# Batch 0's scan and norms in two halves of the tokens, the second half placed beside the first unit's first two products

## The edit

Batch 0's tokens are cut in two halves of 512. The first half goes through row sums, decay, scan, residual, second norm, transposes and gain in the prelude. The second half's first two scans come at the end of the prelude; the rest of its chain is put into the loop of steps, between the matmuls of steps 1 to 3 (P2 and P1 of unit 0), and P6 waits for it. A scan of the second half begins from the first half's last column. The row sums are computed twice over 64 rows, so that the high and the low part of the decay lie in rows 0 to 31 and 32 to 63 and one matmul of 64 rows spreads both, in place of two of 32. GpSimd normalizes batch 1 in place of ScalarE; ScalarE copies all transposed tiles out of PSUM in place of VectorE; the second norm's statistics come from `bn_stats` in place of ScalarE's squares; part of the gains moves to ScalarE.

```diff
 def ready_b(eng, n, q, kh):
     if k == F1:
-        eng.wait_ge(fn_rdy, T * (b + 1))
+        eng.wait_ge(fn_rdy, 3 * T if b else {Q2: 4, Q0: 8, Q1: 12, Q3: 16}[q])
...
 # GpSimd
+pool.wait_ge(rs_rdy, 3)
+for i in range(T):
+    nc.gpsimd.tensor_scalar(zt1[:, i, :], xs[1][:, i, :], st[:, NORM1 + 1, RS, i:i + 1],
+                            st[:, NORM1 + 1, NB, i:i + 1], ALU.mult, ALU.add).then_inc(z_rdy[1], 1)
...
 # TensorE, the order of its queue
-for t in range(T):
-    decay_tile(t)
-    token_tile(1, t)
-states()
-for i in range(T):
-    row_sums(1, i)
-for i in range(T):
-    token_tile(2, i)
+        if i == 6:                       # in the loop over row_sums(0, i)
+            decay_tile(0, 0)
+            decay_tile(0, 1)
+decay_tile(0, 2)
+states(0, 0)
+decay_tile(0, 3)
+states(0, 1)
+decay_tile(0, 4)
+token_tile(1, 0)
+for t in range(5, T):
+    decay_tile(0, t)
+    states(0, t - 3)
+    token_tile(1, t - 4)
+    row_sums(1, t - 5)
+for t in range(5, T):
+    states(0, t)
+    token_tile(1, t - 1)
+token_tile(1, 7)
+row_sums(1, 3)
+token_tile(2, 0)
+decay_tile(1, 0)
+token_tile(2, 1)
+decay_tile(1, 1)
+token_tile(2, 2)
+token_tile(2, 3)
+decay_tile(1, 2)
+decay_tile(1, 3)
+states(1, 0)
+states(1, 1)
+def second_half(gs, k):                  # called between the matmuls of steps 1 to 3
+    if (gs, k) == (1, 1):
+        decay_tile(1, 4)
...
+    if (gs, k) == (3, 3):
+        states(1, 7)
+        for i in range(4, T):
+            token_tile(2, i)
+        for i in range(4, T):
+            row_sums(1, i)
...
 # VectorE
-    nc.vector.tensor_tensor_scan(xn[0][:, t, :], ps[t % 2][:], xn[0][:, t, :], 0.0,
-                                 ALU.mult, ALU.add).then_inc(scan_done, 1)
+def scan(h, t):
+    x = xn[0][:, t, h * HALF:(h + 1) * HALF]
...
+    nc.vector.tensor_tensor_scan(x, (tp if h else ps)[0][:, t % 2 * HALF:(t % 2 + 1) * HALF], x,
+                                 last[:, t:t + 1] if h else 0.0, ALU.mult, ALU.add).then_inc(scan_done, 1)
...
+def second_half():                       # at step 2, before the sums for P6
+    scan(1, 2)
+    scan(1, 3)
+    output(1, 0)
+    output(1, 1)
+    for t in range(4, T):
+        scan(1, t)
+        output(1, t - 2)
+    output(1, 6)
+    moments_2(1, 0)
+    output(1, 7)
+    moments_2(1, 1)
+    norm_begin(NORM2, hi)
+    norm_end(NORM2, 4, hi)
...
 # ScalarE
+def second_half():                       # at step 2, before the split for P6
+    root(NORM2, 4, hi)
+    act.wait_ge(rs_rdy, 5)
+    z_tile(2, 4)
+    z_tile(2, 5)
+    for i in range(4, T):
+        z_copy(2, i)
+        if i + 2 < T:
+            z_tile(2, i + 2)
+    act.wait_ge(z_ev[2], T)
+    for t in TILE_ORDER:
+        x = reg[RF][:, t, HALF:S]
+        nc.scalar.activation(x, x, ACT.Identity, bias=col("b_ffn", t), scale=col("g_ffn", t)).then_inc(fn_rdy, 1)
```

More of the change, by code:

```diff
@@ L230, in build @@
         sel = sb("sel", [P, R])
-        acol = sb("acol", [R, 5])
+        acol = sb("acol", [P, 3])
+        last = sb("last", [P, T])
         with ExitStack() as g:
@@ L275, in build @@
         rs_rdy = sem("rs_rdy")
-        z_rdy = sem("z_rdy")
-        z_tp = sem("z_tp")
-        z_ev = sem("z_ev")
+        z_rdy = [sem(f"z_rdy{n}") for n in range(4)]
+        z_tp = [sem(f"z_tp{n}") for n in range(4)]
+        z_ev = [sem(f"z_ev{n}") for n in range(4)]
         s_tp = sem("s_tp")
+        last_rdy = sem("last_rdy")
         aff_rdy = sem("aff_rdy")
@@ L287, in build @@
         u_done = sem("u_done")
-        xn1_st = sem("xn1_st")
+        xn1_st = [sem(f"xn1_st{i}") for i in range(2)]
         sel_rdy = sem("sel_rdy")
@@ L526, in _ @@
                     at = SCAN_AT + SCAN_STEP * t
-                    if t == 0 and gs == at - 3:
-                        sp.wait_ge(dec_rdy, 2)
+                    if t == 0 and gs == at - 1:
                         for h in range(2):
[L530 to L535, removed]
+                            sp.wait_ge(xn1_st[h], 16 * 4)
+                        sp.wait_ge(dec_rdy, 4)
+                        sp.wait_ge(dt_mm, 4)
                         sp.dma_start(x_slot, xn1_d[0]).then_inc(xn1_in, 16)
@@ L746, in states @@
-            def states():
-                pe.wait_ge(scan_done, T)
-                pe.wait_ge(z_ev, 2 * T)
-                for i in range(T):
-                    if i >= 2:
-                        pe.wait_ge(u_done, i - 1)
-                    transposes(tp[i % 2], lambda t: xn[0][:, t, i * P:(i + 1) * P]).then_inc(s_tp, 1)
+                pe.wait_ge(z_rdy[n], i + 1)
+                if n == 0:
+                    if i >= 2:
+                        pe.wait_ge(z_ev[0], i - 1)
+                    dst, src = tp[i % 2], zt[:, i % 2]
+                elif n == 1:
+                    pe.wait_ge(z_ev[0], T)
+                    if i:
+                        pe.wait_ge(z_ev[1], i)
+                    dst, src = tp[0], zt1[:, i]
+                else:
+                    if i == 0:
+                        pe.wait_ge(scan_done, T)
+                    elif i == 1:
+                        pe.wait_ge(dt_v, 3)
+                        pe.wait_ge(dt_abs, 3)
+                    else:
+                        pe.wait_ge(z_ev[2], i - 1)
+                    if i == 4:
+                        pe.wait_ge(u_done, 2 * T)
+                    dst, src = (ps if i < 4 else tp)[i % 2], zt[:, i % 2]
@@ new lines, in token_tile @@
+                if n == 2 and i >= 4:
+                    late = late_zt(i)
+                    transposes(dst, lambda t: late[:, t // 4, t % 4 * P:(t % 4 + 1) * P]).then_inc(z_tp[n], 1)
+                else:
+                    transposes(dst, lambda t: src[:, t * P:(t + 1) * P]).then_inc(z_tp[n], 1)
+            def row_sums(b, i):
+                h, j = divmod(i, 4)
+                pe.wait_ge(z_ev[b], i + 1)
+                if b and i == 0:
+                    pe.wait_ge(dt_v, 1)
+                    pe.wait_ge(dt_abs, 1)
+                if b and i == 4:
+                    pe.wait_ge(z_ev[2], 7)
+                dst = tp[0] if b and h else ps[1]
+                for t in range(T):
+                    last_mm = nc.tensor.matmul(dst[64 * h:64 * h + 64, h * HALF + j * P:h * HALF + (j + 1) * P],
+                                               wgain[:, t, :],
+                                               xn[b][:, t, i * P:(i + 1) * P], start=t == 0, stop=t == T - 1)
+                if j == 3:
+                    last_mm.then_inc(dt_mm, 1)
@@ new lines, in decay_tile @@
+            def decay_tile(h, t):
+                if h == 0 and t == 0:
+                    pe.wait_ge(bsel_rdy, 1)
+                    pe.wait_ge(dec_rdy, 1)
+                if h == 1 and t == 0:
+                    pe.wait_ge(dec_rdy, 2)
+                    pe.wait_ge(z_ev[1], T)
+                if t >= 2:
+                    pe.wait_ge(scan_done, T * h + t - 1)
+                rows = slice(2 * h * R, 2 * (h + 1) * R)
+                nc.tensor.matmul((tp if h else ps)[0][:, t % 2 * HALF:(t % 2 + 1) * HALF], bsel[rows, t * P:(t + 1) * P],
+                                 dec_q[rows], start=True, stop=True).then_inc(dec_bc, 1)
@@ new lines, in states @@
+            def states(h, t):
+                pe.wait_ge(scan_done, T * h + t + 1)
+                if h == 0 and t == 0:
+                    pe.wait_ge(z_ev[0], T)
+                if T * h + t >= 2:
+                    pe.wait_ge(u_done, T * h + t - 1)
+                for j in range(4):
+                    c0 = h * HALF + j * P
+                    last_t = nc.tensor.transpose(tp[1][:, t % 2 * HALF + j * P:t % 2 * HALF + (j + 1) * P],
+                                                 xn[0][:, t, c0:c0 + P], ident[:])
+                last_t.then_inc(s_tp, 1)
@@ L758, in _ @@
             for t in range(T):
-                last = nc.tensor.matmul(ps[1][0:R, 0:1], wsel[:, t, :], col("b_ssm", t), start=t == 0, stop=t == T - 1)
-            last.then_inc(dtb_mm, 1)
+                last_mm = nc.tensor.matmul(ps[1][:, 0:1], wrep[:, t, :], col("b_ssm", t), start=t == 0, stop=t == T - 1)
+            last_mm.then_inc(dtb_mm, 1)
             pe.wait_ge(wgain_rdy, 1)
+            pe.wait_ge(dtb_rdy, 1)
             for i in range(T):
@@ L848, in _, with root @@
             act.dma_start(cols[:], a["cols"]).then_inc(col_in, 16)
-            def root(q, n):
+            def root(q, n, sl=slice(0, T)):
                 act.wait_ge(rec_rdy, n + 1)
[L853 to L868, removed]
-                                             ACT.Copy).then_inc(z_ev, 1)
@@ L908, in _, with z_tile @@
-            root(0, 0)
-            tokens(0)
+                nc.scalar.activation(st[:, q, RS, sl], st[:, q, REC, sl], ACT.Sqrt).then_inc(sqrt_rdy, 1)
+            def z_tile(n, i):
+                if i >= 2:
+                    act.wait_ge(z_tp[n], i - 1)
+                dst, src, q = zt[:, i % 2, :], xs[0][:, i, :], NORM2 if n else NORM1
+                if n:
+                    if i == 4:
```

(208 more changed lines are left out.)

317 lines of the change are left out of this document (127 added, 190 removed).

## The program it belongs to

```python
# layer 0, for each batch; r is the row and c the column of the 32 x 32 features
xn = layer_norm(x) * g_ssm + b_ssm                     # over the 1024 features of a token
dt = softplus(einsum("bsrc,c->bsr", xn, w_dt) + b_dt)  # one number per token and row
# M[t, j] = exp(sum of dt * -exp(log_A) over tokens j+1..t): a linear recurrence over the tokens,
# state[t] = exp(-dt[t] * exp(log_A)) * state[t-1] + xn[t]
ssm_out = state + x
fn = (layer_norm(ssm_out) * g_ffn + b_ffn).reshape(b, s, 1024)
h = gelu(fn @ W1 + bb1)                                # 1024 -> 4096
x = ssm_out + (h @ W2 + bb2)                           # 4096 -> 1024
# layer 1
std = group_norm(x, gamma, beta)                       # 32 groups of channels
q, k, v = (conv1x1(std, W, b) for W, b in ((Wq, bq), (Wk, bk), (Wv, bv)))
a = softmax(q @ k / 32)
x = x + conv1x1(a.T @ v, Wd, bd)
```

## Where the time went without the edit

| | |
|---|---|
| median of 3 runs | 2324.16 us (2323.92 to 2324.39) |
| the profiled execution | 2321.9 us, span 2320.1 us |
| TensorE busy | 2250.4 us, 97% |
| VectorE busy | 1824.5 us, 79% |
| ScalarE busy | 1176.0 us, 51% |
| GpSimd busy | 134.0 us, 6% |
| granted clock of TensorE, mean | 0.987 |

### Profiler output for the unedited kernel

How to read it: one execution, slowest core, us unless ns; L and a number is a source line. 1 busy time by engine, 2 the same in 40 slices (tenths; PEclk the granted TensorE clock), 3 DMA queues, 4 the chain that set the end, 5 groups by cost and what they waited for, 6 DMA issues and landing times.

```text
span 2320.1 us, 25784 instructions
## 1 busy us (share of the span) xinstructions
PE 2250.4 (97%) x10120; PEld 1854.2 (80%) x10120; DVE 1824.5 (79%) x1784; ACT 1176.0 (51%) x1266; POOL 134.0 (6%) x119
## 2 busy tenths in 40 slices
PE   4979999999999999999999999999999999999999
PEld 3767777778888888888888887888888888888887
DVE  7587888888688888876887789876876788767766
ACT  3565345445465463553544554436754553377442
POOL 1000000000000000000000000000010000000100
PEclk9699999999999999999999999999999999999999
DMA  3436536535646674244352755255357643553652
GB/s 155 163 78 161 140 87 163 139 82 128 172 128 176 222 171 104 62 109 109 91 109 55 200 138 171 37 139 124 64 135 210 188 121 53 129 129 54 153 146 82
DMA packets 149399, 294.55 MB, mean 127 GB/s; under 512 B 6048, under 2 KB 30624, under 8 KB 149280
## 3 DMA queue, kind: packets, MB, share of 16 engines
q0 software_dynamic: 52272, 106.96, 26.5%
q1 hardware_dynamic: 96864, 185.88, 22.7%
q10 hardware_dynamic: 144, 0.06, 0.0%
HBM read 212.92 MB, written 29.36 MB: 104 GB/s over the span
## 4 chain that ended last, share of the span: by engine, by line
PE 86%; DVE 10%; issue 2%; ACT 2%; DMA 0%; DVEq 0%; SPq 0%; ACTq 0%
PE ps L833 82%; PE tp L707 2%; DVE ring_lo L1286 2%; PE ps L725 1%; DVE pb_lo L1286 1%; PE ps L734 1%; DVE pb_raw L1375 1%; DVE pb_raw L1376 1%; DVE pb_raw L1370 1%; DVE vs L1327 1%; DVE reg_w L1314 1%; DVE pb_raw L1374 0%; DVE pb_raw L1369 0%; DVE reg_h L1432 0%; ACT pb_hi L973 0%
## 5 line engine op out<-in xcount | busy, mean ns | idle before, releaser
L833 PE MATMUL ps<-pb_hi,ring_hi 128*128 128x512 f32 x3136 | 970.9, 391 | 25.9 <-DVE pb_lo L1286 20.0
L833 PE MATMUL ps<-pb_lo,ring_hi 128*128 128x512 f32 x3136 | 966.6, 389 | 0.0
L833 PE MATMUL ps<-pb_hi,ring_lo 128*128 128x512 f32 x3136 | 966.3, 389 | 0.0
L833 PEld LDWEIGHTS ps<-pb_hi,ring_hi 128*128 128x128 f32 x3136 | 585.1, 188 | 155.1 <-issue 33.8
L833 PEld LDWEIGHTS ps<-pb_hi,ring_lo 128*128 128x128 f32 x3136 | 589.0, 188 | 123.3
L833 PEld LDWEIGHTS ps<-pb_lo,ring_hi 128*128 128x128 f32 x3136 | 589.1, 188 | 122.9
L951 ACT ACTIVATE ring_hi<-reg_w 128x1024 fp32r<-128x1024 f32 x192 | 203.9, 1062 | 367.6 <-PE ps L833 313.6
L1286 DVE TENSOR_TENSOR ring_lo<-reg_w,ring_hi 128x1024 fp32r<-128x1024 f32 x192 | 234.2, 1220 | 82.8 <-ACT ring_hi L951 82.6
L951 ACT ACTIVATE ring_hi<-reg_h 128x1024 fp32r<-128x1024 f32 x108 | 115.2, 1066 | 288.4 <-PE ps L833 222.0
L1432 DVE TENSOR_TENSOR reg_c<-reg_c,ps 128x1024 f32<-128x1024 f32 x124 | 150.9, 1217 | 119.9 <-PE ps L833 119.9
L973 ACT ACTIVATE pb_hi<-pb_raw 128x1024 fp32r<-128x1024 f32 x116 | 123.1, 1061 | 162.0 <-DVE pb_raw L1376 61.3
(11 more groups left out here) (197 smaller groups left out, 1624.7 us busy)
## 6 DMA issues: line engine op xcount, KB each, us to landing
reg_w<-in_L_conv_W SPq DMA_DIRECT2D x64, 1024.0 KB, 5.2
reg_w<-in_L_conv_W POOLq DMA_DIRECT2D x32, 1024.0 KB, 8.4
reg_h<-reg_h POOLq DMA_DIRECT2D x16, 1024.0 KB, 8.0
reg_f<-reg_f POOLq DMA_DIRECT2D x13, 1024.0 KB, 9.2
reg_f<-x_scratch SPq DMA_DIRECT2D x24, 512.0 KB, 7.2
reg_w<-reg_w POOLq DMA_DIRECT2D x10, 1024.0 KB, 8.0
reg_c<-reg_c POOLq DMA_DIRECT2D x9, 1024.0 KB, 8.0
x_scratch<-reg_c SPq DMA_DIRECT2D x16, 512.0 KB, 6.7
```

Source lines behind the costliest of these rows:

```text
L833: last = nc.tensor.matmul(ps[h][:, e * HALF:(e + 1) * HALF], w[:, e * P:(e + 1) * P], m, start=p in (P1, P5, P2) and k == 0 and i == 0, st ...
```

## Forecast, written ahead of the run

TensorE runs no feed-forward product until 139.63 us, then is fed at 5.56 us a step, so the products' start counts. P6 at 145 us plus 2, against 162, leaves 16 to 18 us: 2307 us, 2288 to 2323.

## On the chip

Slower: a run takes 0.6% more time than it did.

The changed kernel takes 2338.91 us (median of 4 runs, 2338.33 to 2339.31) against 2324.27 us before (median of 4 runs): ratio 1.006, 95% interval 1.0044 to 1.0076, so 14.6 us slower. The profiled execution took 2338.33 us with a span of 2336.6 us; TensorE is busy for 2251.4 us, VectorE for 1821.8 us, ScalarE for 1182.5 us and GpSimd for 140.5 us, almost what they were.

The account below looks back on a forecast made before the run.

Parts of the forecast that it names:

- decays, scans and adds of half the length cost about half: Prelude, VectorE: half-length scans at about 1.15 us each (2.29 / 2), with half adds, half statistics and a norm some 25 us.
- P2 starts near 92 us (82 to 105): End of the prelude: the first feed-forward product was to start 47 us earlier than the 139.6 us before.
- the first decay was put at 44 us: Prelude: decays wait for four row sums, not eight, so the first comes at 44 us instead of 59.8.
- P6 follows P2 by 53 us: Second half's chain from P2's start: 9 us until VectorE, 21 VectorE, 12 and 6 ScalarE and gains, 5 sums and splits.
- 162 - 147: P6's start: 139.6 + 22 = 162 us before, against 92 + 53 = 145 plus 2 after; said to leave 16 to 18.
- The 2 us at half clock: At P6's start, after a new wait of about 30 us: TensorE loses 2 us more at half clock.
- The way that was named for a slower kernel: Prelude: TensorE stays at half clock and waits on GpSimd's tiles; P2 near 112, P6 at 168, 2330 us; slower 0.09.

## Afterwards

### Why the prediction was wrong

The forecast was a gain of 16 to 18 us (2307 us, 2288 to 2323); the kernel became 14.6 us slower.

**The main cause is the placing of the second half beside P2 and P1**, the first two products, with P6, the first product that reads the second half, waiting for it. With that alone undone, the second half's chain ahead of P2 and all else as in the change, the kernel took 2325.4 us instead of 2338.9, the time before within its uncertainty (2324.3). P2 then starts 33 us later and P6 still 7.7 us sooner, at 166.6 instead of 174.3 us, and P7 11.3 us sooner. Hiding the two products, 23.5 us, stretched the chain that P6 waits for by more.

**Where the placing loses: in-order queues.** VectorE got to the next scan at 122.2 us, although the two scans before it had ended at 101.4; the splits for the products stood in front, and the last of them waited for the matmuls of step 0. Taking two scans and two adds ahead of the split that waits brought the time to 2329.9 us. At the other end VectorE had nothing to do for 15.6 us while ScalarE normalized, and afterwards made sums, splits and an eviction one after the other with TensorE waiting. Filling that gap with evictions and half of the gains brought 2331.6 us, and both together 2326.1 us. So 12.8 of the 13.5 us come back with the placing left as it is, some of them because VectorE takes half of ScalarE's gains.

**The prelude lost as much again.** With the first decays ahead of three row sums, ScalarE's tiles 6 and 7 ahead of batch 1's square root and the absolute value of the row sums ahead of four gains, the time fell on both arrangements: from 2338.9 to 2327.6 us (some 3 us of that by faster matmuls early in the execution, which the edit does not touch) and from 2325.4 to 2315.3. With both losses undone the kernel is 9 us faster than before. What GpSimd's tiles, ScalarE's copies and the new statistics give or cost, each alone, no run shows.

**Step by step:**

- That decays, scans and adds of half the length cost about half held: a scan took 1.27 us against 2.29, and 1.15 was assumed.
- That P2 starts near 92 us (82 to 105) failed: 109.8 us, 17.8 later. First, the first decay was put at 44 us. Its low part was ready at 47.4, and TensorE spread it at 56.5: the transposes of two tiles stood in front, of which the first waited for ScalarE, which waited for the square root of batch 1's norm, which needs the statistics of all of batch 1; and row sums of the second half stood in front too. That order of the queues was left out and cost 9.2 us. Second, from the first decay to P2 48 us were counted and 53.2 passed.
- That P6 follows P2 by 53 us was mis-sized: 64.5 us. The terms were 9 us until VectorE gets there (12.4 measured), 21 for scans, adds and statistics (29.1, as scans and adds waited for decays and states given between matmuls), 18 for ScalarE (15.6) and 5 for sums and splits (7.4, with an eviction in it that was not counted). With the late P2 this puts P6 at 174.3 us instead of 145, 29 of the 32 us between the forecast and the time.
- A term was left out: P7 waits 3.9 us. As the trace reads, that is because batch 1's softplus on ScalarE, made in step 0 before (from 142.39 us, as the row below shows), was moved to step 4 (184.56 to 189.14 us), next to the products' own splits; with the placing undone P7 still waits 2.4 us.
- The sum has a slip: 162 - 147 is 15 us, not 16 to 18. With P6's measured start before, 163.0, it is 16.
- The 2 us at half clock were right: P6's first step took 7.5 us (174.29 to 181.81) against 5.44 of a step at full clock in the trace before (three in 163.03 - 146.71), and its first pair of matmuls 1.19 us against 0.62 at a granted clock of 1.00. The Trainium skill, "TensorE: Matmul & The Clock Gate" (Part 1: The HAM clock gate), says that the clock is at half or at full rate and nothing between. The windows agree where they hold one rate (0.50 before, 1.00 after).
- The way that was named for a slower kernel (2330 us, with P2 at 112 us) came near P2's start by luck, on another road. TensorE was not at half clock through the whole prelude: the granted clock was 1.00 from 60 to 90 us, and 0.62 and 0.67 in the two stretches of 10 us behind. Nor did TensorE show a wait for GpSimd, whose eight tiles took 9.43 us in all and were done at 69.8 us.

Timeline of ScalarE before, the softplus of batch 1 in step 0:

```profile
142.39 1.06 ACT L893 ACTIVATE xnat<-xnat 32x1024 f32<-32x1024 f32 x1
```

What stays open: no run moved the softplus or VectorE's sums away from P6 and P7, so what those two cost is read from the traces only. Whether the placing can gain at all with a still better order was not tried, nor was the second half ahead of P2 with VectorE's help on the gains.

### What to carry to other kernels

Work that is put beside products is only hidden if each engine's queue lets it go on: look at what stands in front of the chain's next link on every engine and what that waits for. Count the time to the first product that needs the chain's end, not the start of the first product, and count the chain at the pace of the mixed queues. When a wait is long, see what an idle engine in it could do that now stands behind it.

### What was not expected of the hardware

The clock can fall after a wait is over. With the second half's chain ahead of P2, TensorE came to P2 after 3.92 us of waiting, and before that had worked at a granted clock of 0.97 (130 to 140 us). P2's first pairs of matmuls ran at full clock, those from 144.79 us on at half, and from 147.97 us on at full again (granted clock 0.55 from 144.5 to 148 us, 1.00 from 148 to 152). Timeline of TensorE in that kernel:

```profile
143.63 0.62 PE L912 MATMUL ps<-pb_lo,ring_hi 128*128 128x512 f32 x2
...
144.79 1.05 PE L912 MATMUL ps<-pb_hi,ring_hi 128*128 128x512 f32 x2
...
147.97 0.62 PE L912 MATMUL ps<-pb_lo,ring_hi 128*128 128x512 f32 x2
```

That step took 7.1 us (143.09 to 150.23), as much as P2's first step took with the placing, where it began at half clock (109.76 to 116.78).

ScalarE's table loads stood out in step 4. Timeline of ScalarE after the change:

```profile
184.56 0.68 ACT L968 ACTIVATE xnat<-tp,acol 64x512 f32<-64x512 f32 x1
185.27 1.28 ACT L974 ACT_TABLE_LOAD   x1
186.56 0.63 ACT L974 ACTIVATE xnat<-xnat 128x512 f32<-128x512 f32 x1
187.22 1.28 ACT L979 ACT_TABLE_LOAD   x1
188.51 0.63 ACT L979 ACTIVATE xnat<-xnat 128x512 f32<-128x512 f32 x1
```

Of 4.6 us, 2.6 are two loads, each 1.28 us with the next operation right behind. The Trainium skill, "ScalarE: Activation LUTs" (What ACT_TABLE_LOAD costs), gives about 1283 ns for the load and about 1380 ns more for a drain, 2.66 us a switch. The load agrees, the drain does not: here the operation before ends about 0.03 us ahead of the load (184.56 + 0.68 against 185.27) and the next starts 0.01 us after it, so a switch costs 1.3 us, and the measurement decides.

By the changed kernel's profile GpSimd normalized a tile of 128x1024 in 1.19 us on average; VectorE took 0.81 us for the same form. The Trainium skill, "GPSIMD Engine Reference" (4.1 Engine selection), calls one-input elementwise work on it roughly line-rate. A ratio of 1.5 fits that only loosely.
